# Audio tower on one core: GpSimd splits keys first, and the experts' down product comes one pair later

### What does this kernel compute?

```python
# cross attention
scores = jnp.einsum('bqd,bkd->bqk', qh, kh) / temperature
attn = jax.nn.softmax(scores, axis=2)
out = jnp.einsum('bqk,bkd->bqd', attn, vh)
...
out = out + residual
out = (out - mean) * jax.lax.rsqrt(var + LN_EPS) * gamma + beta
# router and experts
router_logits = jnp.einsum('bsd,ed->bse', x, router_w) + bias
hg = jnp.einsum('bsd,efd->bsef', x, shared_w_gate)
hu = jnp.einsum('bsd,efd->bsef', x, shared_w_up)
shared_out = jnp.einsum('bsef,edf->bsd', jax.nn.silu(hg) * hu, shared_w_down)
...
topk_p, topk_i = jax.lax.top_k(router_probs, K)
topk_p = topk_p / (jnp.sum(topk_p, axis=-1, keepdims=True) + 1e-09)
```

### Which lines change?

GpSimd splits a chunk's keys before it waits for the values' buffer, and the powers of the variance come one chunk later in its order; the last batch but one's two powers move from ahead of the experts' weights to between their pieces (ahead of the fifth and the tenth of 18). Router steps are cut in two (`less`, `scale`, the second `share`), each at a tile or pair of its own. The experts get four sets of inner values (`ac`, `a_hi`, `a_lo`) and of gates in place of three; TensorE issues up(n + 4) ahead of down(n), with PSUM still in three sets. The end of a chunk moves: ScalarE's copy by one pair, VectorE's final addition from pair 3 to pair 6 or 8.

```diff
-GATED = [len([n for n in range(1, NSEQ) if n % SETS == u]) for u in range(SETS)]
+ASETS = 4
+GSETS = 4
+GATED = [[n for n in range(1, NSEQ) if n % GSETS == u] for u in range(GSETS)]
...
-              ("pe", "logits", 0, 30, 59), ("dve", "logits", 0, 32, 64), ("act", "exp", 0, 33, 67),
-              ("dve", "exp", 0, 34, 69), ("dve", "top", 0, 35, 72), ("dve", "top", 1, 36, 74),
-              ("dve", "choose", 0, 37, 77), ("dve", "choose", 1, 38, 79), ("dve", "share", 0, 40, 82),
...
+              ("pe", "logits", 0, 30, 59), ("dve", "logits", 0, 32, 63), ("dve", "less", 0, 33, 65),
+              ("act", "exp", 0, 34, 67), ("dve", "exp", 0, 35, 69), ("dve", "scale", 0, 36, 70),
+              ("dve", "top", 0, 37, 72), ("dve", "top", 1, 38, 74),
+              ("dve", "choose", 0, 39, 77), ("dve", "choose", 1, 40, 79), ("pe", "place", 0, 41, 81),
+              ("dve", "share", 0, 42, 82), ("dve", "share", 1, 43, 83), ("dve", "place", 0, 44, 85),
...
         sg = [region_k.take(MT) for _ in range(SETS)]
-        a_hi = [region_k.take(MT, dtype=F16) for _ in range(SETS)]
-        a_lo = [region_k.take(MT, dtype=F16) for _ in range(SETS)]
+        ac = [region_k.take(MT) for _ in range(ASETS)]
+        a_hi = [region_k.take(MT, dtype=F16) for _ in range(ASETS)]
+        a_lo = [region_k.take(MT, dtype=F16) for _ in range(ASETS)]
...
+        gt = [region_c.take(MT)] + [gates32[:, n * MT:(n + 1) * MT] for n in range(GSETS - 1)]
...
-                u = n % SETS
-                if c or n > SETS:
-                    sp.wait_ge(s["gated_ready"], PAIRS * c + n - SETS if n > SETS
-                               else PAIRS * (c - 1) + (30, 31, 32)[u])
+                u = n % GSETS
+                if c or n > GSETS:
+                    sp.wait_ge(s["gated_ready"], PAIRS * c + n - GSETS if n > GSETS
+                               else PAIRS * (c - 1) + GATED[u][-1])
+                elif u == 0:
+                    sp.wait_ge(s["pv_done"], TILES * B)
...
-                    if c and n == 8:
+                    if c and n == 12:
...
                 pool.wait_ge(s_kf[u], 16 * (n // 2 + 1))
-                pool.wait_ge(s_vf[u], 16 * (n // 2 + 1))
-                if n >= 2:
-                    pool.wait_ge(s_vt[u], 32 * (n // 2))
-                elif n == 1:
-                    pool.wait_ge(s["first_ps"], R * NCH + 1)
                 pool.wait_ge(s["ones_ready"], 1)
                 own.link(g.tensor_copy(kh[:, at], kf[u]))
                 g.tensor_tensor(kl[:, at], kf[u], kh[:, at], ALU.subtract).then_inc(s["klo_ready"], 1)
+            def split_values(b, c):
+                n = TURN[b, c]
+                u = n % 2
+                pool.wait_ge(s_vf[u], 16 * (n // 2 + 1))
+                if n >= 2:
+                    pool.wait_ge(s_vt[u], 32 * (n // 2))
+                elif n == 1:
+                    pool.wait_ge(s["first_ps"], R * NCH + 1)
                 own.link(g.tensor_copy(vt[u][:, 0], vf[u]))
                 g.tensor_tensor(vt[u][:, 1], vf[u], vt[u][:, 0], ALU.subtract).then_inc(s["v_split"], 1)
...
                     split_tail(b)
+                    if b == 0:
+                        split_tail_values(b)
+                    continue
+                split(b, c)
+                if b and c == 0:
+                    split_tail_values(b)
                     if b == 1:
                         ones_columns(1)
-                    continue
-                split(b, c)
+                split_values(b, c)
...
-                        if t // 4 == c:
+                        if t // 4 + 1 == c:
                             power_of_variance(3 * B + 2 * (b - 2) + n + 1)
-            for n in range(2):
-                power_of_variance(3 * B + 2 * (B - 2) + n + 1)
             pool.wait_ge(s["pv_done"], TILES * (B - 1))
             for n in range(3 * NWP):
+                if n in (4, 9):
+                    power_of_variance(3 * B + 2 * (B - 2) + (4, 9).index(n) + 1)
                 part = slice((n % NWP) * (NSEQ * 128 // NWP), (n % NWP + 1) * (NSEQ * 128 // NWP))
...
-                if c and m == (0 if c < 3 else 1):
+                if c and m == (1 if c < 3 else 2):
                     chunk_done(c - 1)
...
+                elif what == "less":
                     own.link(v.tensor_tensor(probs[:, :, 0:E], probs[:, :, 0:E],
                                              den[:].unsqueeze(2).broadcast_to((P, R, E)), ALU.subtract))
...
-                if c and m == 3:
+                if c and m == (6 if c < 3 else 8):
                     chunk_done(c - 1)
...
-            for n in range(ALLP):
+            for n in range(-1, ALLP):
                 c, m = n // NSEQ, n % NSEQ
-                if n + SETS < ALLP:
-                    up(n + SETS)
+                if n + SETS + 1 < ALLP:
+                    up(n + SETS + 1)
+                if n < 0:
+                    continue
```

More of the change, by code:

```diff
@@ L190 @@
               ("pe", "x", 1, 28, 56), ("act", "x", 1, 29, 59), ("dve", "low", 0, 30, 60), ("dve", "low", 1, 31, 62),
-              ("pe", "logits", 0, 30, 59), ("dve", "logits", 0, 32, 64), ("act", "exp", 0, 33, 67),
-              ("dve", "exp", 0, 34, 69), ("dve", "top", 0, 35, 72), ("dve", "top", 1, 36, 74),
-              ("dve", "choose", 0, 37, 77), ("dve", "choose", 1, 38, 79), ("dve", "share", 0, 40, 82),
-              ("pe", "place", 0, 39, 81), ("dve", "place", 0, 42, 85), ("dve", "gates", 0, 44, 88),
-              ("pe", "gates", 0, 45, 90), ("act", "gates", 0, 46, 93), ("pe", "gates", 1, 46, 93),
-              ("act", "gates", 1, 47, 96)]
+              ("pe", "logits", 0, 30, 59), ("dve", "logits", 0, 32, 63), ("dve", "less", 0, 33, 65),
[3 more added lines that the diff above has]
+              ("dve", "share", 0, 42, 82), ("dve", "share", 1, 43, 83), ("dve", "place", 0, 44, 85),
+              ("dve", "gates", 0, 45, 88), ("pe", "gates", 0, 46, 90), ("act", "gates", 0, 47, 93),
+              ("pe", "gates", 1, 47, 93), ("act", "gates", 1, 48, 96)]
 END_STEPS = [("dve", "sum", 0, 0, 45), ("dve", "sum", 1, 0, 46), ("dve", "stats", 0, 0, 47), ("dve", "stats", 1, 0, 48),
@@ L478, in tower @@
         region_c.at = 0
-        ac = [region_c.take(MT) for _ in range(SETS)]
-        assert region_c.at <= 2 * T
         region_k.at = KSET
@@ L483, in tower @@
         sg = [region_k.take(MT) for _ in range(SETS)]
-        a_hi = [region_k.take(MT, dtype=F16) for _ in range(SETS)]
-        a_lo = [region_k.take(MT, dtype=F16) for _ in range(SETS)]
+        ac = [region_k.take(MT) for _ in range(ASETS)]
+        a_hi = [region_k.take(MT, dtype=F16) for _ in range(ASETS)]
+        a_lo = [region_k.take(MT, dtype=F16) for _ in range(ASETS)]
         fin = region_k.take(MT // P, C)[0:P]
-        gt = [gates32[:, n * MT:(n + 1) * MT] for n in range(SETS)]
+        region_c.at = 0
+        gt = [region_c.take(MT)] + [gates32[:, n * MT:(n + 1) * MT] for n in range(GSETS - 1)]
         gates_dram = nc.dram_tensor("gates_dram", [E, B * T], F32).ap()
@@ L511, in tower @@
         s_tail = sem("tail_in")
-        s_gt = [sem(f"gates_in{u}") for u in range(SETS)]
+        s_gt = [sem(f"gates_in{u}") for u in range(GSETS)]
         s_vt = [sem(f"v_turned{u}") for u in range(2)]
@@ L702, in _ @@
             for name, n in (("klo_ready", 2), ("mx_free", 1),
-                            ("up_free", SETS), ("down_done", SETS), ("fin_out", 16)):
+                            ("up_free", SETS), ("down_done", ASETS), ("fin_out", 16)):
                 if n:
@@ L794, in split_tail, with split_tail_values @@
                                 ).then_inc(s["klo_ready"], 1)
+            def split_tail_values(b):
                 if b:
@@ L807, in split @@
                 pool.wait_ge(s_kf[u], 16 * (n // 2 + 1))
+                pool.wait_ge(s["ones_ready"], 1)
+                own.link(g.tensor_copy(kh[:, at], kf[u]))
+                g.tensor_tensor(kl[:, at], kf[u], kh[:, at], ALU.subtract).then_inc(s["klo_ready"], 1)
+            def split_values(b, c):
+                n = TURN[b, c]
+                u = n % 2
                 pool.wait_ge(s_vf[u], 16 * (n // 2 + 1))
@@ L814, in split @@
                     pool.wait_ge(s["first_ps"], R * NCH + 1)
-                pool.wait_ge(s["ones_ready"], 1)
-                own.link(g.tensor_copy(kh[:, at], kf[u]))
-                g.tensor_tensor(kl[:, at], kf[u], kh[:, at], ALU.subtract).then_inc(s["klo_ready"], 1)
                 own.link(g.tensor_copy(vt[u][:, 0], vf[u]))
@@ L858, in low_part @@
                 pool.wait_ge(s["a_hi_ready"], n + 1)
-                g.tensor_tensor(a_lo[u], ac[u], a_hi[u], ALU.subtract).then_inc(s["a_lo_ready"], 1)
+                g.tensor_tensor(a_lo[n % ASETS], ac[n % ASETS], a_hi[n % ASETS], ALU.subtract).then_inc(s["a_lo_ready"], 1)
             for n in range(ALLP):
@@ L1113, in high_part @@
                 act.wait_ge(s["down_done"], n + 1)
-                a.activation(a_hi[u], ac[u], ACT.Copy).then_inc(s["a_hi_ready"], 1)
```

(23 more changed lines are left out.)

### What did one profiled run look like?

One profiled execution on the slowest core, in us unless ns is written; L12 is line 12 of the kernel. 1 busy time (PEld: TensorE's weight loads), 2 busy tenths in 40 slices (PEclk: granted clock), 3 DMA queues, 4 the chain that ended last, 5 costly groups with the idle time before them and its releaser, 6 DMA issues. The chain is left out here.

```text
span 1562.4 us, 30459 instructions
## 1 busy us (share of the span) xinstructions
PE 1474.2 (94%) x11724; PEld 990.9 (63%) x11724; DVE 1027.5 (66%) x1973; ACT 723.1 (46%) x1272; POOL 579.1 (37%) x632
## 2 busy tenths in 40 slices
PE   2889999999999899999999999999999999999998
PEld 2556765766666677777777777778875444444444
DVE  2844434555566667677877787755647877876766
ACT  1331122122111255566655556557665665555654
POOL 2220001001101467703460237002995664555655
PEclk9999999999999999999999999999999999999999
DMA  8431110110000278803270236000234343344443
GB/s 202 123 108 31 24 34 18 31 34 21 22 21 28 71 157 178 181 5 63 62 163 6 64 62 136 6 20 3 84 90 114 121 140 109 119 137 118 149 129 106
DMA packets 143907, 128.47 MB, mean 82 GB/s; under 512 B 86971, under 2 KB 124307, under 8 KB 142739
## 3 DMA queue, kind: packets, MB, share of 16 engines
q1 hardware_dynamic: 127186, 110.65, 28.4%
q0 software_dynamic: 2272, 12.06, 2.5%
q10 hardware_dynamic: 14304, 3.81, 1.5%
HBM read 106.24 MB, written 5.28 MB: 71 GB/s over the span
## 5 line engine op out<-in xcount | busy, mean ns | idle before, releaser
L993 ACT ACTIVATE region_c<-ps 128x720 f16<-128x720 f32 (+1 forms) x228 | 175.5, 770 | 233.0 <-PE ps L1903 232.9
L859 POOL TENSOR_TENSOR region_k<-region_c,region_k 128x480 f16<-128x480 f32 x198 | 217.0, 1098 | 165.2 <-ACT region_k L1114 164.9
L1355 DVE TENSOR_TENSOR region_c<-ps,region_c 128x720 f16<-128x720 f32 (+1 forms) x228 | 206.1, 904 | 96.6 <-ACT ps L994 94.4
L1731 PE MATMUL ps<-region_k 128*128 128x360 f16 (+1 forms) x752 | 241.6, 321 | 3.7 <-DVE region_k L1184 2.3
L1733 PE MATMUL ps<-region_k 128*128 128x360 f16 (+1 forms) x752 | 240.8, 320 | 0.0
L1732 PE MATMUL ps<-region_k 128*128 128x360 f16 (+1 forms) x752 | 240.6, 320 | 0.0
L1360 DVE TENSOR_REDUCE region_c<-ps 120x1 f32<-120x512 f32 x252 | 173.6, 689 | 74.8 <-PE ps L1868 72.8
L1933 PE MATMUL ps<-region_k,region_c 128*120 128x129 f16 (+1 forms) x1368 | 179.0, 220 | 2.0 <-ACT region_c L993 2.0
L1934 PE MATMUL ps<-region_k,region_c 128*120 128x128 f16 (+1 forms) x1368 | 178.2, 219 | 0.0
L994 ACT ACTIVATE ps<-ps 128x720 f32<-128x720 f32 (+1 forms) x228 | 174.4, 765 | 0.0
L1933 PEld LDWEIGHTS ps<-region_k,region_c 128*120 128x120 f16 (+1 forms) x1368 | 162.7, 133 | 12.4 <-ACT region_c L993 2.5
(11 more groups left out here) (275 smaller groups left out, 2727.9 us busy)
## 6 DMA issues: line engine op xcount, KB each, us to landing
gates<-gates_dram SPq DMA_DIRECT2D x384, 120.0 KB, 2.8
region_c<-in_k SPq DMA_DIRECT2D x56, 256.0 KB, 2.9
region_c<-in_v SPq DMA_DIRECT2D x56, 256.0 KB, 3.2
region_c<-in_WcT POOLq DMA_DIRECT2D x8, 1024.0 KB, 6.4
region_c<-in_experts SPq DMA_DIRECT2D x18, 352.0 KB, 3.0
gates<-band_dram SPq DMA_DIRECT2D x26, 189.0 KB
region_c<-in_k POOLq DMA_DIRECT2D x14, 256.0 KB, 3.0
region_k<-region_c SPq DMA_TRANSPOSE x120, 3.2
```

The source lines that it names most:

```text
L859: g.tensor_tensor(a_lo[u], ac[u], a_hi[u], ALU.subtract).then_inc(s["a_lo_ready"], 1)
L993: a.activation(halves(p_hi[u][0:parts]), st, ACT.Exp).then_inc(s["p_hi_ready"], 1)
L1355: v.tensor_tensor(halves(p_lo[u][0:parts]), two(2 * u, parts), halves(p_hi[u][0:parts]), ALU.subtract).then_inc(s["lo_ready"], 1)
L1731: mm(o, wh[:, m, j], xh[:, j:j + w], start=(j == 0), stop=False)
```

### How fast was the old version?

| | |
|---|---|
| median of 3 runs | 1561.85 us (1560.49 to 1564.17) |
| the profiled execution, its own time | 1564.24 us |
| its span in the trace | 1562.4 us |
| TensorE busy | 1474.2 us (94%) |
| VectorE busy | 1027.5 us (66%) |
| ScalarE busy | 723.1 us (46%) |
| GpSimd busy | 579.1 us (37%) |
| mean granted TensorE clock | 0.992 |

### What was expected?

TensorE, busy 94% of the span, was taken as the bound, so only idle and lower-clock time could go. Attention 5, experts' start 6, experts 5 and end 0.6 summed to about 17 us: 1545 us, range 1539 to 1554.

### What happened to the run time?

Change in run time: -1.2%.

The changed kernel takes 1544.85 us (median of 4 runs, 1541.31 to 1547.66) against 1563.01 us (1560.49 to 1565.57) for the kernel before. The ratio is 0.9883, with a 95% interval of 0.9858 to 0.9908. The profiled execution has a span of 1545.9 us against 1562.4 us.

A forecast was written before the change was run, and what follows sets the result against it.

The forecast's parts named there:

- Keys first gives 5 us in the attention: Attention: maxima of the next batch wait 6.1 us for GpSimd's key split; splitting keys first gives about 5 us back.
- The early split of the weights gives 6 us: Experts' start: GpSimd splits weights tens of us earlier, so 3.23 us idle and 2.8 us at lower clock go; 6 us.
- One more pair of slack for the down product gives most of 5 us: Experts: 1.8 us more slack exceeds the longest low-half wait, 1.3 us; part of 5 us back of about 9.
- The final addition comes when the transposes are done: Experts: VectorE, idle 12.4 us for a chunk's transposes, adds once they are done; part of the same 5 us back.
- 0.6 us at the end: End of the experts: one down product more follows the last up product; 0.6 us, added to the sum of gains.
- The way to end slower: Norms: GpSimd's later powers delay ScalarE's exponentials 2 to 3 us at each of some four norms; 1568 us; slower, chance 0.03.

### Why was the prediction right, and where it was not?

The forecast was 1545 us, a range of 1539 to 1554 us, and a chance of 0.92 for faster; measured were 1544.85 us against 1563.01 us. The sum was right. One of its terms had the wrong cause, and that the total came out so close is in part luck: by stretches the attention gave 3.1 us more than forecast, and about as much was missing elsewhere (the start of the experts 0.5 to 0.8 us, the end 0.6 us, and the stretch ahead of the first score, which was not in the sum, went 1.7 us the other way).

Wherever one part is said to be put back, the kernels compared have plain copies in place of the transposing transfers of the values; that pair differs by 17.8 us, the real one by 18.2 us.

**The main cause.** The kernel is bound by TensorE, and no work was taken away; 16.5 us of its waits and slow time went, from three places. (1) Attention, 8.1 us (633.4 to 625.3 us from first score to last weighing): mostly GpSimd's order, since with that order alone put back the attention took 5.3 us more, of the 7.5 us that it gains in that pair, and the kernel 5.8 us. (2) The experts' start, 3.3 us of idle time and 2.8 us of lower clock: with the two powers alone back ahead of the weights the kernel took 7.0 us more. (3) The rest of the experts' stage, 4 to 5 us of its 6.7 us: the moved end of a chunk. With the down product at its old place, putting ScalarE's copy and VectorE's final addition back lengthened the stage by 4.9 us; with the later down product, VectorE's final addition alone, back at pair 3, lengthened it by 6.4 us.

**"Keys first gives 5 us in the attention."** Right in its mechanism, too small in its size: 8.1 us. The forecast counted only TensorE's direct wait for the key split, 6.1 us, now 1.0 us. Two things were not counted. GpSimd's wait for the values' buffer, with the key split behind it, also held up the power of a norm: ScalarE stood idle 3.96 us for it, and TensorE 2.0 us for the exponential behind it. And the shorter router steps of VectorE took 1.5 us off the waits of the maxima: with the steps whole the attention took 626.1 us against 624.6 us. The two together explain 6.8 of 7.5 us; the rest is open, and so is what the keys' place, the tail's and the powers' each gave, since they were put back together.

**"The early split of the weights gives 6 us."** Right. TensorE's idle time of 3.23 us is gone, and the first matmuls of the stage start 0.20 us apart and not 0.40 us. Put back alone, it cost 3.6 us in the gap and 1.9 us in the stage. About 0.9 us of the lost clock was made up later in the stage, so the worth of the part by stretches is 5.5 us.
The Trainium skill, TensorE: Matmul & The Clock Gate, section "Part 1: The HAM clock gate (the "warmup" mystery)", gives a start-to-start time of N / 1.2 GHz while the array is cold and N / 2.4 GHz plus about 2.5 ns once warm, which makes an estimate of 400 and 202.5 ns for 480 columns. The trace agrees: 0.40 us, then 0.20 us, at granted clocks of 0.50 and 1.00.

**"One more pair of slack for the down product gives most of 5 us."** Wrong. This is the step that failed: the 5 us were a sum of this slack and the moved final addition, and the slack gave none of them. The waits for the low half did go, from 8.0 to 0.8 us, but most came back as waits of the up products for VectorE, from 2.5 to 7.2 us. With up(n + 3) in place of up(n + 4) and all else as changed, the kernel took 1540.50 us against 1540.31 us, the stage 379.0 us against 379.6 us, and the two waits were 5.3 and 2.2 us against 0.8 and 7.2 us. The prediction said that a part would move to the up products; all of it did. TensorE's waits lie where the router's steps run beside the pairs and VectorE is busy 6.9 to 8.4 of 10 us or waits for ScalarE, 4.75 us once behind two table loads. One more pair of lead, for which the fourth set of inner values is there, only moves the place where TensorE waits for VectorE, since an up product still needs the PSUM banks that VectorE's product of three pairs before sets free. That this is why is argued from the kernel's order: a fourth set of those banks was not tried, and neither were three sets of inner values.
The Trainium skill, Perfetto Trace Analysis, section "Optimization Strategy", says that a gap that repeats on the engine that should be saturated can mean too few buffers. Here the use of a fourth buffer behind VectorE's product, by one more pair of lead, changed the waits from 7.5 to 8.0 us in all, so that buffer was not what was short; whether the PSUM banks were, no run here shows.

**"The final addition comes when the transposes are done."** This half sentence named what carries the experts' gain, with no size of its own. VectorE's idle time of 12.4 us ahead of the additions looked harmless, since TensorE, the bound engine, did not wait then. But VectorE is on the path of every pair, and its lead over TensorE is short: with the addition back at pair 3 it stood still for 4.49 us in each of three chunks where nothing else disturbs it, and shortly after each TensorE waited 1.86 us for its product. These three waits are 5.6 of the 6.4 us. With ScalarE's copy one pair early as well, the stage took 8.5 us more, and 4.9 us more at up(n + 3), the lead of the kernel before.
It also had to move: the later down product with the old end of a chunk lengthens the stage by 4.2 us (388.1 against 383.9 us), since the transposes then come one pair of up products later.

**"0.6 us at the end."** Not seen: the stage is 0.6 us shorter, not longer, with the earlier down product, and the tail 5.8 us against 5.9 us. At the very end TensorE's waits for low halves are 0.8 us with the later down product and 1.3 us with the earlier one; the stage as a whole gained nothing from it.

**The way to end slower**, GpSimd's later powers holding up the norms and with them ScalarE's exponentials, did not come about. From the first score to the last weighing ScalarE waits once for a power in either kernel, at a norm whose power the change left in its chunk, and that wait fell from 3.96 to 2.11 us; at the norms whose powers now come later it has no wait for them.

### What carries over to other kernels?

Where several engines work in order, ask of each instruction not only who waits for it, but what stands behind it while it waits: a key split behind a buffer wait held a power, a norm and an exponential. A slack engine's idle time is free only as long as it stays ahead of the bound one; put its steps for another engine's late result where that result is there. And before adding a set of buffers to a pipeline, see which wait is next in line: here one more pair of slack took the wait for low halves from 5.3 to 0.8 us, and nothing off the time.

### What did the runs show of the hardware?

The granted clock in the first 78 us differs between executions, and the time of that part goes with it. The view of stretches of the changed kernel's profiled execution, and then of the changed kernel with plain copies, a chunk's end as before and up(n + 3):

```profile
0.00:39.00 39.00, 11.04 (x80) 7.96 (x80) 13.73 (x21) 7.66 (x12) 8.06 (x17) 0.69 0.78 204
39.00:78.00 39.00, 32.92 (x200) 19.98 (x201) 30.89 (x39) 13.19 (x18) 9.61 (x6) 0.79 0.41 114
```

```profile
0.00:39.00 39.00, 12.95 (x95) 9.26 (x96) 11.94 (x22) 8.16 (x13) 8.20 (x17) 1.00 0.87 213
39.00:78.00 39.00, 31.89 (x208) 19.51 (x206) 33.55 (x43) 13.82 (x22) 9.61 (x6) 1.00 0.39 112
```

TensorE is busy 11 to 13 us of the first 39 us in both, yet the granted clock is 0.69 in one and 1.00 in the other. These two also differ in the kind of transfer. A pair that is the same program until the first score is the second one and the changed kernel with plain copies: there the clock was 0.67 and 0.84 in the two stretches, against 1.00 and 1.00, with TensorE busy 12.8 and 13.0 us of the first 39, and the first score came at 527.8 against 525.8 us. Over all executions of the changed kernel the mean granted clock is 0.982, 0.983, 0.995 and 0.996, and the times are 1547.66, 1546.47, 1543.23 and 1541.31 us in that order. Other kernels do not keep that order: with VectorE's addition alone put back, the slowest of four executions, 1550.50 us, had a clock of 0.995, and one of 1546.43 us had 0.986. So about 2 us of a difference between two single runs may be this alone, more is scatter of another cause, and small parts of a change are better read from stretches cut at the same instructions than from the whole time. What makes the clock differ was not tried.
